# Row minima of negated scores in place of row maxima and a negation

## The edit

VectorE's reduction now scales the sum of its two inputs by -1 and reduces with min, so that it writes negated scores and the negated row maximum at once. ScalarE's exponential takes the negated scores with a scale of -1 and that value as bias. The separate negation, its tile and its semaphore are gone; ScalarE waits for each tile's reduction (`scored`) rather than for the negation of a pair.

```diff
             def exp_scores(u, i):
                 o = 4 * u + i
-                act.wait_ge(negs, 2 * u + i // 2 + 1)
-                act.activation(score[:, o % NS, :], score[:, o % NS, :], ACT.Exp, bias=neg[:, o % NS:o % NS + 1]).then_inc(exps, 1)
+                act.wait_ge(scored, o + 1)
+                act.activation(score[:, o % NS, :], score[:, o % NS, :], ACT.Exp, scale=-1.0, bias=low[:, o % NS:o % NS + 1]).then_inc(exps, 1)
...
-                dve.tensor_tensor_reduce(score[:, o % NS, :], ps[:, S_BANK + o % 3, :], winc[:, w0:w0 + T], 1.0, -3.0e38,
-                                         ALU.add, ALU.max, mx[:, o % NS:o % NS + 1]).then_inc(scored, 1)
-
-            def negate(u, half):
-                o = 4 * u + 2 * half
-                dve.wait_ge(scored, o + 2)
-                dve.tensor_scalar(neg[:, o % NS:o % NS + 2], mx[:, o % NS:o % NS + 2], -1.0, None, ALU.mult).then_inc(negs, 1)
+                dve.tensor_tensor_reduce(score[:, o % NS, :], ps[:, S_BANK + o % 3, :], winc[:, w0:w0 + T], -1.0, 3.0e38,
+                                         ALU.add, ALU.min, low[:, o % NS:o % NS + 1]).then_inc(scored, 1)
...
                     if 0 <= u + LEAD < NH:
                         make_skewed(u + LEAD, half)
-                    if 0 <= u < NH:
-                        negate(u, half)
```

More of the change, by code:

```diff
@@ L169, in adaln_layer @@
         score = sb("score", [P, NS, T])
-        mx = sb("mx", [P, NS])
-        neg = sb("neg", [P, NS])
+        low = sb("low", [P, NS])
         pT = sb("pT", [P, NPT, NB, T])
@@ L259, in adaln_layer @@
         p_in = [sem(f"p_in{i}") for i in range(NW)]
-        s_ps, scored, negs, exps, t_ps, pt_cp, pv_ps, pv_cp = (sem(n) for n in (
-            "s_ps", "scored", "negs", "exps", "t_ps", "pt_cp", "pv_ps", "pv_cp"))
+        s_ps, scored, exps, t_ps, pt_cp, pv_ps, pv_cp = (sem(n) for n in (
+            "s_ps", "scored", "exps", "t_ps", "pt_cp", "pv_ps", "pv_cp"))
         x1_done, stats2, rstd2_done, pool_chain = (sem(n) for n in ("x1_done", "stats2", "rstd2_done", "pool_chain"))
@@ L1124, in make_skewed, with score_min @@
                                   mask_t[:, 2 * (u % 2) + k, :, :], ALU.add).then_inc(m_done, 1)
-            def score_max(u, i):
+            def score_min(u, i):
                 o = 4 * u + i
@@ L1243, in slot @@
                     if 0 <= u < NH:
-                        score_max(u, 2 * half)
-                        score_max(u, 2 * half + 1)
+                        score_min(u, 2 * half)
+                        score_min(u, 2 * half + 1)
                     if half == 0:
```

## What the kernel has to compute

```python
scores = jnp.einsum('bhqd,bhkd->bhqk', Q, K) * scale
...
scores = scores + c2p + p2c
probs = jax.nn.softmax(scores, axis=-1)
ctx = jnp.einsum('bhqk,bhkd->bhqd', probs, V)
```

## The kernel as it stood

| what | value |
|---|---|
| time, median of 3 | 1301.3 us (1290.73 to 1306.34) |
| time of the profiled execution | 1306.38 us |
| its span | 1304.6 us |
| TensorE busy | 1134.3 us (87%) |
| VectorE busy | 792.9 us (61%) |
| ScalarE busy | 734.1 us (56%) |
| chain that ended last, TensorE's share | 67% |
| chain, VectorE and ScalarE | 12% and 6% |
| granted TensorE clock, mean | 0.938 |

### Profiler output for the unedited kernel

The page is one execution under the profiler, slowest core; times in us unless marked ns, Lnnn a source line. Parts: engine busy times, 40 slices in busy tenths (PEclk is TensorE's granted clock), DMA queues, the critical chain, the costliest instruction groups (busy, mean ns, idle before and its releaser), DMA issues.

```text
span 1304.6 us, 25333 instructions
## 1 busy us (share of the span) xinstructions
PE 1134.3 (87%) x8215; PEld 811.7 (62%) x8215; DVE 792.9 (61%) x2345; ACT 734.1 (56%) x1304; POOL 615.0 (47%) x587
## 2 busy tenths in 40 slices
PE   1329999999899999999999998999999898999990
PEld 1217666666567566666666675666666466999980
DVE  7227657658657766776677567667666464333335
ACT  3007667677567666765766676576777631333330
POOL 0546425544744665366448536562641231344445
PEclk9999979889889998988999899899999999999995
DMA  7279899799879998997999999789998324566645
GB/s 188 65 203 300 244 284 299 207 275 274 254 210 305 285 241 252 290 258 210 277 289 272 252 281 277 213 239 306 294 273 245 100 77 127 164 206 208 204 151 199
DMA packets 372591, 303.22 MB, mean 232 GB/s; under 512 B 26878, under 2 KB 360767, under 8 KB 372319
## 3 DMA queue, kind: packets, MB, share of 16 engines
q1 hardware_dynamic: 367918, 292.24, 78.8%
q0 software_dynamic: 4544, 9.38, 2.0%
HBM read 202.82 MB, written 100.73 MB: 233 GB/s over the span
## 4 chain that ended last, share of the span: by engine, by line
PE 67%; DVE 12%; issue 6%; ACT 6%; DMA 3%; POOL 3%; SPq 2%; DVEq 0%; POOLq 0%; ACTq 0%
PE ps L486 41%; PE ps L587 14%; PE ps L489 9%; ACT score L812 3%; POOL expert_rows L979 2%; DMA winp<-skewed 2%; DVE stage L1123 1%; DVE neg L1140 1%; POOL x_pair L926 1%; DVE score L1134 1%; PE ps L607 1%; ACT pT L806 1%; ACT L837 1%; ACT L835 1%; SPq L309 1%
## 5 line engine op out<-in xcount | busy, mean ns | idle before, releaser
L812 ACT ACTIVATE score<-score,neg 128x512 f32<-128x512 f32 x512 | 341.6, 715 | 281.3 <-DVE neg L1140 279.8
L934 POOL TENSOR_TENSOR mask_t<-mask_sb,D_sb 128x512 f32<-128x512 f32 x256 | 266.4, 1049 | 395.2 <-DVE stage L1123 395.1
L1134 DVE CUSTOM_DVE_ANT_0 score<-ps,winc 128x512 f32<-128x512 f32 x512 | 333.6, 686 | 113.3 <-PE ps L489 112.0
L806 ACT ACTIVATE pT<-ps 128x512 f32<-128x512 f32 x512 | 276.3, 586 | 68.0 <-PE ps L587 67.9
L587 PE MATMUL ps<-id_sb,score 128*128 128x128 f32 x2048 | 292.1, 288 | 22.2 <-ACT pT L806 22.2
L587 PEld LDWEIGHTS ps<-id_sb,score 128*128 128x128 f32 x2048 | 240.1, 148 | 36.0 <-issue 19.0
L489 PE MATMUL ps<-id_sb,winp 128*128 128x128 f32 (+1 forms) x1024 | 241.2, 294 | 0.0
L1123 DVE TENSOR_TENSOR stage<-ps,mask_t 128x512 f32<-128x512 f32 x256 | 176.0, 687 | 90.7 <-PE ps L486 85.0
L486 PE MATMUL ps<-k_rows,q_rows 73*128 73x320 bf16 (+3 forms) x1024 | 207.8, 285 | 5.3 <-DMA winp<-skewed 4.9
L489 PEld LDWEIGHTS ps<-id_sb,winp 128*128 128x128 f32 (+1 forms) x1024 | 140.3, 145 | 74.2 <-issue 33.4
L486 PE MATMUL ps<-pT 128*128 128x128 f32 (+1 forms) x940 | 160.9, 328 | 0.8 <-ACT pT L904 0.8
(11 more groups left out here) (192 smaller groups left out, 1030.3 us busy)
## 6 DMA issues: line engine op xcount, KB each, us to landing
skewed<-stage SPq DMA_DIRECT2D x256, 256.0 KB, 4.0
winc<-skewed SPq DMA_DIRECT2D x128, 512.0 KB, 4.9
winp<-skewed SPq DMA_DIRECT2D x128, 512.0 KB, 6.3
pT<-in_w_cat SPq DMA_DIRECT2D x39, 576.0 KB, 4.0
parts<-part SPq DMA_DIRECT2D x96, 128.0 KB
k_rows<-parts SPq DMA_DIRECT2D x64, 168.0 KB
q_rows<-parts SPq DMA_DIRECT2D x32, 192.0 KB
pT<-expert_rows SPq DMA_DIRECT2D x39, 130.0 KB, 2.2
```

What stands on the lines that cost most here:

```text
L806: act.activation(pT[:, u % NPT, :, i * P:(i + 1) * P], ps[:, PT_BANK + o % 2, :].rearrange("p (n q) -> p n q", n=NB), ACT.Copy).then_inc(p ...
L812: act.activation(score[:, o % NS, :], score[:, o % NS, :], ACT.Exp, bias=neg[:, o % NS:o % NS + 1]).then_inc(exps, 1)
L934: pool.tensor_tensor(mask_t[:, 2 * (u % 2) + k, :, :], mask_sb[:, :].unsqueeze(1).to_broadcast([P, NB, P]), D_sb[:, n % 2, k, :, h].unsque ...
L1134: dve.tensor_tensor_reduce(score[:, o % NS, :], ps[:, S_BANK + o % 3, :], winc[:, w0:w0 + T], 1.0, -3.0e38, ALU.add, ALU.max, mx[:, o % NS ...
```

## Timing with the edit

Run time went down by 2.7%.

The changed kernel takes 1260.6 us (median of 4, 1257.73 to 1277.13) against 1297.6 us (median of 4) before. The ratio is 0.9729, with a 95% interval of 0.9672 to 0.9786, so it is faster by about 2.7%. The ratio compares executions in the chip's faster state alone, so it is not quite the quotient of the two medians.

What follows compares the result with a forecast made beforehand. The prediction took TensorE to set the pace where the change acts. About 11 us from earlier exponentials in seven batches and some 5 us from the clock gave about 16 us, so 1286 us, range 1262 to 1303 us.

Steps and rivals of the forecast that it cites:

- nearly all off the path: VectorE's 256 negations of 275 ns: removing them frees 70.5 us of VectorE's time, nearly all not on TensorE's chain of waits.
- the sum: The forecast gain of about 16 us: about 11 us from earlier exponentials and some 5 us from the clock.
- By the table loads: Slot with two table loads: exponentials wait 1.08 us for the negation; loads could start that much earlier, in seven batches.
- After the gate: TensorE's waiting after the gate: 0.43 us for late exponentials goes, in seven batches; 0.51 us for the mask addition stays.
- The shorter stall by the table loads: Stretch 500 to 516 us, clock 0.68, about 5 us lost: sparing part would give some 5 us more over the batches.
- The way to the other side: Earlier exponentials only shift TensorE's waits; its clock falls longer once more a batch, 7 x 2 us, giving about 1315 us.
- the term for the clock: The some 5 us over the batches from a shorter low-clock stretch around the stall by the table loads.

## Afterwards

### Why the prediction was right in direction and too small

The main cause of the gain, shown by the runs: before the change, VectorE's negation of two columns was held up while GpSimd worked, for about 1.65 us at six places that TensorE waited for, and TensorE's clock fell behind these stalls. With the negation left in its old place but done by a reduction, which GpSimd did not hold up, the kernel took 0.972 of the time before (0.9666 to 0.9774); the change itself took 0.9729 (0.9672 to 0.9786). With the reduction in that place of each batch alone it took 0.987 (0.9776 to 0.996), and with it everywhere else 1.0007 (0.9953 to 1.0061).

- **The removed negations lie "nearly all off the path", so the sum has no term for them.** This is the step that failed. By count it is true: with the other 248 made reductions, nothing was gained. But six were on the path: at one of them the negation ran from 472.38 us for 1.66 us, until GpSimd's multiplication ended at 474.02 us; the exponentials, the copy of the context and 16 small products of TensorE stood behind it, and TensorE stalled 2.07 us. The mean of 275 ns, against 160 ns for one undisturbed, was the sign in the page's row that some were held up.
- **By the table loads the exponentials come about 1.1 us earlier, seven times.** The mechanism was right in size: TensorE's stall there fell from 2.40 to 1.20 us. But the gain did not need it: with the reduction in the old place this stall stayed at 2.39 us in all seven batches, and the time was as good. Between that kernel and the changed one TensorE's waits for ScalarE fell by 15.1 us, and its waits for the transfer of the skewed rows (position scores that come back by DMA) rose by 9.0 us (7.6 to 16.6 us).
- **After the gate a wait of 0.43 us for the late exponentials goes, and one of 0.51 us for the mask addition stays.** The first did go. The waits for the mask addition there went from 0.51 and 1.06 us to one of 1.51 us. Together 0.5 us a batch were gained.
- **The shorter stall by the table loads spares about 5 us of low clock over all batches.** The direction was right and the size too small. In the 12 us behind each of these seven stalls the clock was 0.57 to 0.86 before, and 1.00 after in all but one batch (0.86); by length and clock that is, as an estimate, about 24 us lost before and 2 us after. The six stalls that the prediction did not see lost about 16 us more in the 8 us behind each of them (0.57 to 0.79), by the same estimate. Part of this was lost again behind other waits, as the next point says. In all, TensorE's busy time fell by 40.8 us for the same 8215 products, and the mean granted clock rose from 0.938 to 0.972. That the clock has a price of its own is shown by a kernel with products that nobody reads put into the two longest stalls of each batch: what TensorE waited for came no earlier, yet the clock was 0.980 and the time 0.983 of before (0.9764 to 0.99).
- **The way to the other side: the waits only move, and the clock falls once more often in a batch.** The waits did move, to transfers, and the clock fell behind some of them (0.53 from 279.6 to 294.2 us, behind a wait of 2.24 us). But over the whole run it fell less.

The forecast of 1286 us thus erred by the term for the negations, which it did not have, and by the term for the clock. The measured 1260.6 us lies 1.4 us below the range in microseconds. The forecast was made from 1301.3 us, and the kernel before is now at 1297.6 us; as shares of 1301.3 us the forecast is 0.988 and the range 0.970 to 1.001, and the measured ratio of 0.973 lies just inside. Most of the chance, 0.74, was on a change within 2%, and 0.22 on the faster outcome that came. That the ratio falls inside the range is in part luck, as the main cause was not in the sum.

The Trainium skill, SBUF — State Buffer, section "Who interferes with whom", states that VectorE and GpSimd share one port pair as an exclusive lock, that a `tensor_scalar` can take part in this and that a `tensor_reduce` never does on trn2. The traces agree: 37 of 256 tensor-scalar negations took over 0.25 us, and none of 256 reductions.

The Trainium skill, TensorE: Matmul & The Clock Gate, section "What's actually happening", states that the array's clock is set by how busy TensorE has been recently. The traces agree: the clock was 0.980 with the stalls filled and 0.938 with them empty.

Open is how the gain splits between its two sources, the earlier exponentials and the end of the hold-ups, as either one shortens the six stalls. With the negations kept, held up as much as before or more, but moved ahead of the side work and the mask addition, the kernel took 0.986 of before (0.9794 to 0.9919). Without a negation but with the exponentials held behind the mask addition it took 0.984 (0.9786 to 0.989); with the reduction, whose exponentials come equally late, 0.972; with the change 0.973. So on top of the end of the hold-ups the earlier exponentials add about a hundredth if the change is set against the kernel without a negation, and nothing if it is set against the one with the reduction. Why these two, with the same stalls in their traces, differ in time is open as well.

### What to carry to other kernels

When a tiny operation's mean time is well above that of a single undisturbed one (275 against 160 ns here), list the long ones and look at what GpSimd does in the same moments; what follows each of them decides its worth, not their sum. A TensorE stall in a stretch that TensorE bounds costs more than its own length where the clock falls behind it, so price a stall by the granted clock of the stretch after it. Where a small VectorE operation next to GpSimd work can't be removed, try another operation for the same value first: here one changed line gave the gain of the whole rewrite.

### What the hardware showed that was not expected

A held-up operation does not always get its turn between two GpSimd instructions. In the kernel before, 31 of the 37 held-up negations ended within 0.05 us of the end of the one GpSimd instruction that they had met. The one at 472.38 us is of these: it ended at 474.04 us, though GpSimd went on at 473.97 us with three multiplications without a gap. But one negation waited through a whole row of them:

```profile
...
570.21 1.26 POOL L960 TENSOR_TENSOR x_res<-x_res,rowsb 128x512 f32<-128x512 f32 x1
...
570.36 4.15 DVE L1140 TENSOR_SCALAR neg<-mx 128x2 f32<-128x2 f32 x1
...
571.43 3.05 POOL L934 TENSOR_TENSOR mask_t<-mask_sb,D_sb 128x512 f32<-128x512 f32 x3
...
574.54 1.33 ACT L812 ACTIVATE score<-score,neg 128x512 f32<-128x512 f32 x2 [6.92 <-DVE neg L1140]
...
```

It began at 570.36 us, 0.15 us after a GpSimd addition, and ended at 574.51 us, with the last of three multiplications that followed it without a gap (571.43 + 3.05 = 574.48 us): 4.15 us for two columns. What made the difference between the two is not shown. The Trainium skill, SBUF — State Buffer, section "Who interferes with whom", states that whoever issues first gets the shared pair for the whole instruction and that the other fully blocks. The 31 agree with a block by one instruction; in this row the negation was blocked until the fourth had finished.

Freed of stalls at one place, TensorE met the next limit at once: waits for the skewed rows' transfer, 4.9 us in all before, 16.6 us after, with stalls of up to 2.38 us. Behind that one the granted clock was 0.50 from 847.2 to 854.0 us.
